# Second layer of a two-layer cross-attention: key exponentials taken from PSUM on ScalarE, ip rows placed by block transpose and transfers

**Trace summary.** One profiled execution on the slowest core, in us unless ns is written; L12 is line 12 of the kernel. 1 busy time (PEld: TensorE's weight loads), 2 busy tenths in 40 slices (PEclk: granted clock), 3 DMA queues, 4 the chain that ended last, 5 costly groups with the idle time before them and its releaser, 6 DMA issues.

```text
span 1350.8 us, 24479 instructions
## 1 busy us (share of the span) xinstructions
PE 1269.6 (94%) x7925; PEld 1049.0 (78%) x7925; DVE 909.4 (67%) x1853; ACT 589.9 (44%) x980; POOL 442.1 (33%) x912
## 2 busy tenths in 40 slices
PE   7999988999999999999999899898998989989987
PEld 7999976777777777777877777787776877778764
DVE  3435456666666666666787787777877778788773
ACT  3324415444444444444444344454444444445442
POOL 1201014323232332423343434434434344344331
PEclk9999999999999999999999999999999999999999
DMA  8568721222131322334250211212112022020121
GB/s 262 175 250 257 284 66 53 68 86 91 53 109 42 110 83 60 103 99 142 76 156 22 82 37 44 77 39 69 49 42 78 23 66 68 28 84 19 47 71 40
DMA packets 93021, 121.80 MB, mean 90 GB/s; under 512 B 33323, under 2 KB 56859, under 8 KB 92639
## 3 DMA queue, kind: packets, MB, share of 16 engines
q1 hardware_dynamic: 88127, 98.24, 23.2%
q0 software_dynamic: 4768, 22.02, 4.9%
HBM read 82.95 MB, written 37.26 MB: 89 GB/s over the span
## 4 chain that ended last, share of the span: by engine, by line
PE 41%; issue 22%; POOL 16%; DVE 5%; ACT 1%; POOLq 1%; DVEq 0%; ACTq 0%
PE a_proj_ps L1184 23%; PE a_s_ps L1098 6%; PE a_t_ps L1118 6%; POOL a_e L728 4%; PE a_o_ps L1161 4%; POOL x_hl L720 3%; POOL a_yx L743 2%; POOL a_dot L752 2%; POOL a_y L747 2%; POOL a_yx L741 2%; POOL a_yx L745 2%; PE a_g_ps L1134 1%; DVE a_fused L1003 1%; PE a_o_ps L1143 1%; DVE a_prod L975 1%
## 5 line engine op out<-in xcount | busy, mean ns | idle before, releaser
L728 POOL TENSOR_TENSOR a_e<-a_e,a_den 128x616 f32<-128x616 f32 (+1 forms) x160 | 191.4, 1197 | 611.1 <-DVE a_den L958 611.1
L1184 PE MATMUL a_proj_ps<-x_hl,wq_hl 128*128 128x512 f32 x1200 | 308.9, 399 | 3.2 <-PEq L118 3.2
L1184 PE MATMUL a_proj_ps<-a_o_hl,wo_hl 128*128 128x512 f32 x1155 | 301.3, 400 | 4.1 <-DVE a_o_hl L931 4.1
L1184 PEld LDWEIGHTS a_proj_ps<-x_hl,wq_hl 128*128 128x128 f32 x1200 | 217.6, 189 | 53.2 <-issue 15.2
L1184 PEld LDWEIGHTS a_proj_ps<-a_o_hl,wo_hl 128*128 128x128 f32 x1155 | 207.5, 189 | 54.4 <-issue 13.4
L875 ACT ACTIVATE a_pT<-a_t_ps 96x1024 f32<-96x1024 f32 x160 | 162.9, 1018 | 103.1 <-PE a_t_ps L1118 103.0
L949 DVE TENSOR_REDUCE a_den<-a_e 128x8 f32<-128x616 f32 (+1 forms) x160 | 124.5, 778 | 116.3 <-ACT a_e L893 116.3
L1134 PEld LDWEIGHTS a_g_ps<-a_gm,a_pT 96*128 96x128 f32 x1280 | 166.2, 191 | 24.7 <-DVE a_prod L975 9.6
L941 DVE TENSOR_REDUCE a_row_max<-a_s_ps 128x8 f32<-128x616 f32 (+1 forms) x160 | 124.7, 779 | 88.3 <-PE a_s_ps L1098 88.3
L1098 PE MATMUL a_s_ps<-a_key_bd,a_q_hl 128*128 128x308 f32 x960 | 176.8, 320 | 4.0 <-DVE a_q_hl L1057 3.6
L1118 PEld LDWEIGHTS a_t_ps<-a_ident,a_e 128*96 128x96 f32 x1280 | 141.9, 129 | 47.7 <-issue 36.2
(11 more groups left out here) (100 smaller groups left out, 1223.8 us busy)
## 6 DMA issues: line engine op xcount, KB each, us to landing
a_res<-xT SPq DMA_DIRECT2D x40, 256.0 KB, 3.0
x1T<-a_outs SPq DMA_DIRECT2D x40, 256.0 KB, 3.1
a_xraw<-x1T SPq DMA_DIRECT2D x40, 256.0 KB, 2.7
a_xraw<-xT SPq DMA_DIRECT2D x35, 256.0 KB, 2.8
a_res<-x1T SPq DMA_DIRECT2D x35, 256.0 KB, 2.8
outT<-a_outs SPq DMA_DIRECT2D x35, 256.0 KB, 3.0
keys<-kst SPq DMA_DIRECT2D x20, 308.0 KB, 7.8
a_key_bd<-keys SPq DMA_DIRECT2D x320, 19.2 KB, 2.1
```

The lines of the kernel that those rows point to most:

```text
L728: nc.gpsimd.tensor_tensor(v, v, r.unsqueeze(3).to_broadcast([P, 2, HG, keys_of(layer)]), ALU.mult).then_inc(prob_done, 1)
L1184: mm = nc.tensor.matmul(bank, w[:, a, k, c * P:(c + 1) * P], rhs[:, b, k, :], start=(k == 0 and a == b == 0), stop=(k == k_of - 1 and a == 1))
```

**Timings so far.**

| | us |
|---|---|
| time of the profiled execution | 1352.72 |
| its span | 1350.8 |
| TensorE busy | 1269.6 (94%) |
| VectorE busy | 909.4 (67%) |
| ScalarE busy | 589.9 (44%) |
| GpSimd busy | 442.1 (33%) |

**Task.**

```python
# x: (8, 512, 640); context: (8, 77, 1024) = 73 text tokens + 4 ip tokens; 20 heads of 32
def layer(x, ctx, second):
    text, ip = ctx[:, :73], ctx[:, 73:]
    q, k, v, k_ip, v_ip = ...                       # projections, split into heads
    p_t = softmax(q @ k.T / sqrt(32))               # over text (first layer: over all 77, and it ends here)
    if second:
        qsem = l2norm(p_t @ text)                   # 1024 wide
        sem = qsem @ l2norm(ip).T                   # (heads, 512, 4)
        p_ip = softmax(q @ k_ip.T / sqrt(32) + 0.5 * sem) * mask
        out = p_t @ v + p_ip @ v_ip
    else:
        out = p_t @ v
    return out @ W_out + b + x
y = layer(layer(x, ctx, False), ctx, True)
```

**Patch.** Only the second layer's work changes, apart from the scale, which moves from the exponential to the keys. The maximum is written negated, and ScalarE takes the exponentials from the score banks, one head and tile at a time (eight per unit), with the maximum as bias and the sum accumulated into `den`; VectorE's subtraction and key sums go. The two Gram products of a unit go to two banks, one of them shared with the transposes. Norms are reduced once per head group; the inverse root is one power on GpSimd in place of three Newton steps. The ip weights are transposed in 32 x 32 blocks by VectorE and put in place by four transfers; TensorE's transposes and ScalarE's copy of them go. The values product is one slot later (lag 8 for 7), and the orders on the engines change.

The diff, cut to its core:

```diff
-    PV_LAG = (6, 7)
-    NEWTON = 4 * NEWTON_STEPS
+    PV_LAG = (6, 8)
...
+        pip = sb("pip", [P, HT * N_IP + BLK - N_IP])
+        pipT = sb("pipT", [P, HT, BLK])
...
+        pip_blocks = bass.AP(pip[:].tensor, pip[:].offset, [list(pip[:].ap[0]), [N_IP, HT], [1, BLK]])
         e_v = [e[:, g, 0:NT * GL].rearrange("p (t h l) -> p t h l", t=NT, h=HG) for g in range(G)]
+        g_bank = [t_ps[:, 0, 0:NT * WIN].rearrange("p (t l) -> p t l", t=NT), g_ps[:]]
...
+        def ip_unit(*a):
+            return of(*a, lag=7, count=G, stride=2, layers=(1,))
...
+            if prev == 0:
+                return [slot - G] if slot >= G else []
+            return {6: [0, 1], 7: [2], 8: [3], 9: [4]}.get(slot, [])
...
-                vip = values_ip.rearrange("(b n) (g j d) -> b n g j d", n=N_IP, j=HG, d=D)
...
+                sp.dma_start(val[WIN:WIN_IP, :], values_ip.rearrange("(b n) c -> b n c", n=N_IP)[b]).then_inc(valip_in, 16)
+        def place_ip(sp, m, par, g, layer):
+            sp.wait_ge(pipT_done, G * (m - B) + g + 1)
+            rows = pT[(par * G + g) % 2][WIN:WIN_IP].rearrange("p h (t q r) -> p (h t) q r", t=NT, r=BLK)
+            for q in range(P // BLK):
+                sp.dma_start(rows[:, :, q, :], pipT[q * BLK:q * BLK + N_IP]).then_inc(ip_in, 16)
...
-            pool.wait_ge(seed_step, 3 * i + 3)
...
+        def ip_logits(pool, m, par, g, layer):
+            q = G * (m - B) + g
+            pool.wait_ge(norm_done, 2 * q + 2)
+            if not first(m - B, g):
+                pool.wait_ge(sem_done, q)
+            nc.gpsimd.tensor_tensor(rnorm[:], norm2[:], neg_half[:], ALU.pow).then_inc(rnorm_done, 1)
+            pool.wait_ge(rnorm_done, q + 1)
+            pool.wait_ge(dot_done, q + 1)
+            nc.gpsimd.tensor_tensor(dot[:], dot[:], rnorm[:].unsqueeze(2).to_broadcast([P, HT, N_IP]), ALU.mult).then_inc(sem_done, 1)
+            pool.wait_ge(sem_done, q + 1)
+            pool.wait_ge(att_done, 10 * (m - B) + 2 * g + 2)
+            if not first(m - B, g):
+                pool.wait_ge(pipT_done, q)
+            nc.gpsimd.tensor_tensor(logit[:], att[:, g].rearrange("p h t n -> p (h t) n"), dot[:], ALU.add).then_inc(logit_done, 1)
...
-                    if v := of(*a, lag=5, count=2 * G, layers=(1,)):
...
+            def exponentials(m, i):
+                g, tp = divmod(i, 2)
+                act.wait_ge(max_done, 10 * m + i + 1)
+                nc.scalar.activation(att[:, g].rearrange("p h t n -> p t h n")[:, 2 * tp:2 * tp + 2],
+                                     s_ps[:, :, 0:GL].rearrange("p b (h l) -> p b h l", l=L)[:, :, :, L_TEXT:L],
+                                     ACT.Copy).then_inc(att_done, 1)
+                act.wait_ge(rden_done, 10 * m + i)
+                for b in range(2):
+                    for h in range(HG):
+                        k = b * HG + h
+                        ex = nc.scalar.activation(e_v[g][:, 2 * tp + b, h, 0:L_TEXT], s_ps[:, b, h * L:h * L + L_TEXT], ACT.Exp,
+                                                  bias=row_max[:, k:k + 1], accum_out=den[:, 0, k:k + 1])
+                ex.then_inc(exp_done, 1)
+            def copy_dot(m, mp, g, layer):
+                q = G * (m - B) + g
+                act.wait_ge(prod_done, HG * q + HG)
+                if not first(m - B, g):
+                    act.wait_ge(logit_done, q)
+                nc.scalar.activation(dot[:], prod[:, :, L_TEXT:L], ACT.Copy).then_inc(dot_done, 1)
...
+                if layer == 1:
+                    nc.vector.tensor_reduce(mx, src, AX.X, ALU.max, negate=True).then_inc(max_done, 1)
+                    return
...
-            def context_norm(m, mp, i, layer, hh):
+            def context_product(m, mp, i, layer, hh):
                 g, hp = divmod(i, 2)
                 h = 2 * hp + hh
-                r = m - B
...
+                dve.wait_ge(g_ready, HG * q + h + 1)
+                if h == 0 and not first(m - B, g):
+                    dve.wait_ge(norm_done, 2 * q)
+                    dve.wait_ge(dot_done, q)
+                nc.vector.tensor_tensor(prod[:, h * NT:(h + 1) * NT, :], g_bank[hh][:, :, 0:L], e_v[g][:, :, h, :],
+                                        ALU.mult).then_inc(prod_done, 1)
+            def context_norm(m, mp, g, layer):
+                q = G * (m - B) + g
+                dve.wait_ge(prod_done, HG * q + HG)
+                if not first(m - B, g):
+                    dve.wait_ge(rnorm_done, q)
+                nc.vector.tensor_reduce(norm2[:], prod[:, :, 0:L_TEXT], AX.X, ALU.add).then_inc(norm_done, 1)
+                dve.wait_ge(norm_done, 2 * q + 1)
+                nc.vector.tensor_scalar(norm2[:], norm2[:], EPS * EPS, None, ALU.max).then_inc(norm_done, 1)
...
-                for t in range(NT):
-                    last = nc.vector.scalar_tensor_tensor(out=fused[:, t], in0=att[:, g, t], scalar=SCALE, in1=dot[two][:, :, t, :],
-                                                          op0=ALU.mult, op1=ALU.add)
-                last.then_inc(ip_step, 1)
...
+                nc.vector.tensor_reduce(ip_max[:], logit[:], AX.X, ALU.max).then_inc(ip_step, 1)
+                dve.wait_ge(ip_step, 5 * q + 1)
+                nc.vector.tensor_tensor(logit[:], logit[:], ip_max[:].unsqueeze(2).to_broadcast([P, HT, N_IP]),
                                         ALU.subtract).then_inc(ip_step, 1)
...
+                nc.vector.tensor_tensor(pip[:, 0:HT * N_IP].rearrange("p (a n) -> p a n", n=N_IP), logit[:],
+                                        ip_den[:].unsqueeze(2).to_broadcast([P, HT, N_IP]), ALU.mult).then_inc(pip_done, 1)
+                dve.wait_ge(pip_done, q + 1)
+                if not first(m - B, g):
+                    dve.wait_ge(ip_in, 16 * (P // BLK) * q)
+                nc.vector.transpose(pipT[:], pip_blocks).then_inc(pipT_done, 1)
...
+                    if su and su[3] == 0:
                         key_sums(*su)
+                        key_sums_inverse(*su)
                     if u := of(*a, lag=4, count=2 * G, layers=(1,)):
-                        context_norm(*u, 0)
-                    if su:
+                        context_product(*u, 0)
+                    if pu and pu[3] == 1:
+                        split_o_lo(*pu)
+                    if su and su[3] == 1:
...
+                        key_sums_inverse(*su)
...
-                    pe.wait_ge(att_done, c - 10 * B)
+                    pe.wait_ge(exp_done, c)
...
+                    pe.wait_ge(prod_done, 20 * (m - B) + 2 * i - 1)
...
-                if not first(r, c):
-                    pe.wait_ge(prod_done, c)
+                if hh == 1 and not first(r, i):
+                    pe.wait_ge(prod_done, 20 * r + 2 * i)
                 buf = pT[(mp * G + g) % 2]
                 for t in range(NT):
-                    mm = nc.tensor.matmul(g_ps[:, t, :], buf[0:WIN, 2 * hp + hh, t * P:(t + 1) * P], gm[0:WIN, :],
+                    mm = nc.tensor.matmul(g_bank[hh][:, t, :], buf[0:WIN, 2 * hp + hh, t * P:(t + 1) * P], gm[0:WIN, :],
                                           start=(t == 0), stop=(t == NT - 1), skip_group_check=True)
                 mm.then_inc(g_ready, 1)
-            def transpose_ip(m, mp, g, layer):
...
-                pe.wait_ge(pip_done, 2 * (G * (m - B) + g) + 2)
-                pe.wait_ge(o_lo, G * m + g)
-                for t in range(NT):
-                    mm = nc.tensor.transpose(o_ps[0:WIN_IP, t * P:(t + 1) * P], pip[:, t, :], ident[:])
...
-                    pe.wait_ge(it_copied, G * (m - B) + g + 1)
-                elif not first(m, g):
+                        pe.wait_ge(valip_in, 16 * (m - B + 1))
+                    pe.wait_ge(ip_in, 16 * (P // BLK) * (G * (m - B) + g + 1))
...
+                    late_scores = su and su[2] == 0 and q
+                    early_scores = su and not late_scores and su[3] == 1
+                    if early_scores:
+                        scores(*su)
                     if tu:
                         transposes(*tu)
-                    su = s_unit(*a)
-                    q, o = slot < G and has_cur, slot >= G and has_prev and has_cur
-                    bank = proj_ps[slot % 2][:]
+                    if su and not late_scores and not early_scores:
+                        scores(*su)
+                    if pu and pu[3] == 1:
+                        values_product(*pu)
                     if q:
-                        if slot == 0:
...
+                        bank = proj_ps[slot % 2][:]
+                        query_bank(n, slot, has_prev)
+                        project(bank, wq_hl, x_hl, slot, range(1))
+                        if late_scores:
+                            scores(*su)
+                        project(bank, wq_hl, x_hl, slot, range(1, 3))
+                        if gu:
+                            gram_product(*gu, 0)
+                        project(bank, wq_hl, x_hl, slot, range(3, KC - 1))
```

(141 more changed lines are left out.)

235 lines of the change are left out of this document (55 added, 180 removed).

**Estimate beforehand.** TensorE was taken to set the pace in the second layer. From 1355 us, less 42 (waits), 21 (transposes) and 3 (tail), plus 5 (new waits), came 1294 us, range 1274 to 1326.

**Effect.** New time over old: 0.9566, so faster.

The changed kernel takes 1298.25 us (median of four runs, 1294.0 to 1299.14); the kernel before took 1356.53 us beside it. The ratio is 0.9566, with a 95% interval of 0.9536 to 0.9595.

A forecast was written before the change was run, and what follows sets the result against it.

The forecast's parts named there:

- The main cause: Second layer: TensorE's ip-weight transposes wait for VectorE, 5.6 us in 85 us; removing the waits gains 42 us.
- The step: The prediction's reasoning on the second layer: TensorE sets the pace; its waits and transpose work go; 1294 us.
- The price of a wait: TensorE's waits for the ip weights, counted at full length: 5.6 times 7.5 is 42 us.
- what removes the wait: Second layer: ip rows go through a VectorE block transpose and four transfers, values product a slot later; 42 us.
- The work of the removed transposes: TensorE, second layer: 2.0 to 3.1 us in 85 us, over eight items 16 to 25 us; 21 in the sum.
- The softmax on ScalarE: Second layer: VectorE loses subtraction and key sums, stays clear of the path; added work lies mostly on ScalarE; no gain summed.
- The allowance for new waits: Score banks held until the exponentials end and values waiting for transfers: 5 us in all.
- The tail: Kernel's end: path loses Newton steps and the 1.87 us copy against a power and transfers; perhaps 3 us net gain.
- Eight exponentials: ScalarE, per pair of tiles: eight at 257 ns, 2.1 us, where one of 0.69 us stood.
- the feared doubling: Slower case: accumulated sums make each exponential about 0.5 us, slots grow 1.5 us, about 1410 us; chance of slower 0.05.
- The power: GpSimd, 16 columns: an estimated 2.7 us, about what the Newton steps cost; GpSimd has slack.
- ScalarE's balance: Second layer, per item: exponentials add 14 us, the copies that go give back about 12 us.

**Why the prediction was right on the total and wrong in several terms.**

The prediction was 1294 us, with a range of 1274 to 1326; the time is 1298.25.

- **The main cause was named rightly.** The step said that most of TensorE's idle time in the second layer was a wait for the ip weights, computed by a chain over VectorE, GpSimd and ScalarE, and that removing it was worth 42 us. The wait was 45.6 us in all and is gone. Merging two groups of small operations of that chain in the kernel before, and nothing else, took it from 1355.5 to 1317.0 us and left 15.8 us of the wait. With dummy transposes made to wait for the weights again the changed kernel took 1361.1 us; with the same transposes placed where the weights are ready, 1304.0. This wait is the main cause of the gain: the shorter chain alone gives 38.6 of some 58 us. The price of a wait was set at its length and is somewhat more: 29.8 us less of it gained 38.6 us, and 47.3 us more cost 57.1. (Of 85 us TensorE was idle for 6.1, not 6.5, and 5.6 of them were this wait.)
- **What shortened the chain was not in the prediction.** In the part of the timeline after 1000 us the chain from the finished norms to the finished weights took 9.8 us before (1009.24 to 1019.02) and 6.8 after (1012.28 to 1019.07). The prediction gave as what removes the wait that the ip rows take another way, by block transpose and transfers, and that the values product comes a slot later. But with dummy transposes at their old place in the new kernel only 7.2 us of waits came back (1306.7 us): the weights are now ready in time even there. Whether the transfers would land in time without the extra slot was not run. Of the 3.0 us that the chain lost in this round, about 2.1 lie in the step from scaled dots to logits and 1.5 in the norms' inverse root and its product with the dots; the subtraction after them took 0.7 us longer. The four multiply-adds on VectorE that made up the first of these steps, with both inputs in SBUF, took 2.46 us beside GpSimd's operations and 0.43 without. The Trainium skill, "SBUF — State Buffer", section "Who interferes with whom", says that a VectorE instruction with two SBUF inputs contends with a GpSimd instruction that reads SBUF, that the port pair which they share is an exclusive lock, and that the order of issue decides who blocks. The traces agree: VectorE operations that began beside a GpSimd operation ended 0.07 to 0.2 us after it.
- **The work of the removed transposes was sized too large.** The step took 0.4 to 0.65 us per group, 16 to 25 us. Put back where they do not wait, they added 11.9 us of busy time and 5.7 us to the kernel: their own spans add up to 24.6 us but overlap with those of other matmuls, and TensorE's idle time, 48.5 us without them, fell by 7.0. TensorE's busy time did fall by 21.1 us with the whole change, but that does not bear the step out: the same transposes, made to wait, gave 1270.6 us of busy time against 1260.4, so about half of the 21.1 came with the waits.
- **The softmax on ScalarE was taken as neutral, and was not.** The step said that VectorE stays clear of the path, and gave the move no gain. With subtraction and key sums back on VectorE the kernel took 1311.0 us, 12.8 more. VectorE was then busy for 63 us of 80, and TensorE waited 10.3 us for the Gram matrix's transfer in place of 4.5 and 3.7 us for queries that VectorE had yet to write. That transfer is issued by SyncE behind the ip transfers, which wait for VectorE; this fits, but which part of the 12.8 us comes by that way is not shown. The second Gram bank, which the sum left out, is worth about 5.8 us (1304.1 without it).
- **The allowance for new waits was too small.** It was 5 us in all. Apart from the wait for the weights TensorE's idle time grew from 35.6 to 48.5 us, so by 12.9: a wait of 6.1 us in the tail, 4.5 us for the Gram transfer, and smaller ones.
- **The tail went the other way.** 3 us less were expected, on the ground that the Newton steps and the 1.87 us copy cost more than the power and the transfers. From the last transposes of probabilities to the end it took 30.1 us before (from 1320.66) and 33.8 after (from 1263.20). In the changed kernel's timeline the transfers stand open (the second fence is the kernel before):

```profile
1279.24 0.71 DVE L1033 STREAM_TRANSPOSE a_pipT<-a_pip 128x512 f32<-128x512 f32 x1
1279.98 2.68 SPq L720 DMA_DIRECT2D a_pT<-a_pipT  x4
...
1284.26 1.94 PE L1164 MATMUL a_o_ps<-a_pT,a_val 100*32 100x512 f32 x8 [6.09 <-issue]
```
```profile
1337.79 0.65 PE L1143 MATMUL a_o_ps<-a_ident,a_pip 128*112 128x128 f32 x4 [3.86 <-DVE a_pip L1027]
...
1338.47 1.87 ACT L882 ACTIVATE a_pT<-a_o_ps 16x2048 f32<-16x2048 f32 x1 [1.75 <-PE a_o_ps L1143]
...
1340.87 1.50 PE L1161 MATMUL a_o_ps<-a_pT,a_val 112*32 112x512 f32 x8
```

  From the block transpose's end to the values product 4.3 us pass, where transposes and copy took 3.1 (1337.79 to 1340.87). TensorE idles for 6.09 us before it, and its granted clock is 0.67 on the mean over the last 17 us, between its two levels of 1.2 and 2.4 GHz; over the last 14.8 us of the kernel before it was 0.88.
- **The new operations were sized well.** Eight exponentials were put at 2.1 us and take 2.4 (one every 0.30 us); the feared doubling to 0.5 us each did not come, since the reading of the accumulator overlaps the next exponential. The power was put at 2.7 us and takes 2.91; the twelve Newton operations took 3.5 us in the round above. ScalarE's balance was off, at no cost that shows: about 2 us more per item were expected, 16 in all, and it gained 49.0; the ip copies that go are five of 1.87 us per item, 9.4 and not 12.

That the total came out within 4.3 us was in part luck, since the errors had opposite signs: transposes (about 20 us forecast, 5.7 measured) and tail (3 us less forecast, 3.7 more found) against the softmax and the bank (0 forecast, 12.8 and up to 5.8 measured). The parts measured one at a time, 38.6, 5.7, 12.8 and 5.8 us, add up to 63 us where the whole is 58, and the 38.6 leave out the last 15.8 us of the wait; so the parts overlap, and they can't be booked one by one. The new order of work on the engines and the power by itself were not run alone.

**What to carry to other kernels.**

Where a full engine waits once per round for the end of a chain of small operations over other engines, as TensorE did here, shortening the chain can be worth more than taking work off any engine (38.6 us against 5.7 and 12.8): look at each small operation's longest duration, not only its mean, and at what GpSimd runs beside it. Merge them, put them ahead of GpSimd's large operations, or place the consumer later in the same slot. To price such a wait, put a dummy consumer where the data are ready and one where they are not; the difference is the price of the wait, free of the work (57.1 us here, for 47.3 us more of waits).

**What the runs showed of the hardware that was not expected.**

- VectorE's 64-column subtraction, both inputs in SBUF, takes 0.225 us with GpSimd idle and 1.21 us at the median in the changed kernel. It begins after a 1.17 us GpSimd operation has begun and ends 0.09 us after it:

```profile
1016.32 1.17 POOL L743 TENSOR_TENSOR a_e<-a_e,a_den 128x584 f32<-128x584 f32 x1
...
1016.65 0.93 DVE L1010 TENSOR_TENSOR a_logit<-a_logit,a_ip_max 128x64 f32<-128x64 f32 x1
```

  GpSimd starts that operation right after the addition whose result the maximum ahead of the subtraction needs, so most rounds pay about 1 us here. TensorE hardly waits for the weights in the changed kernel (0.9 us before the tail, for their transfers), so this costs next to nothing there now.
- An activation with an accumulated sum adds a second ScalarE instruction of 0.19 to 0.25 us, but successive pairs start 0.30 us apart.
- A power on GpSimd took 2.91 us for 16 columns and 5.47 us for 32, about 0.16 us for each added column (2.56 us over 16), against 0.32 us for an addition of 64 columns. The 5.47 us are of one operation ahead of the first layer.
